# Third layer's attention: scores and maxima over the whole array, with zero-padded queries of each head

## The edit

In layer 2 the queries of each head get a buffer of 128 partitions of their own (`head_q[2]`), set to zero once; the 24 rows of the head (three parts of 8) are loaded at the partitions at which the keys of that head lie in `k_stack`, which now holds 4 x 24 rows, and then ones. Maxima contract over 96 rows, scores over 97, the last of which holds the negated maximum. Each query stack is filled by four DMAs rather than one. The rows of constants in DRAM and the DMAs that set them are gone. In layer 3 the row of the maximum moves from 96 to 120, the ones beside it come from a memset rather than from a DMA, and the matmuls contract over 120 and 121 rows. VectorE's memsets at the start of the two stages change with it, and the load times of the stacks within a chunk are spread out.

```diff
@@ -164,7 +164,7 @@
         results = {l: nc.dram_tensor(f"results{l}", [TRASH + TOKENS + 4 * P, P], F32).ap() for l in TOP}
 
 
-        head_rows = nc.dram_tensor("head_rows", [2, HEADS, 4, 8, CHUNK], HALF).ap()
+        head_rows = nc.dram_tensor("head_rows", [2, HEADS, 3, 8, CHUNK], HALF).ap()
 
         x = sb("x", [P, ALL, P])
         xd = sb("xd", [P, ALL, ROW])
@@ -285,7 +285,6 @@
         rotated = prob[:, 2, :]
         shared_h = probT
         cT3 = oT[:, 1, :]
-        q_stack = qT[:, 0:2, :].rearrange("p a c -> p (a c)").bitcast(HALF).rearrange("p (g c) -> p g c", g=4)
         k_stack = kT[:, :, :].rearrange("p a c -> p (a c)").bitcast(HALF).rearrange("p (g c) -> p g c", g=4)
         nm_rows = xnT[0:4, 0:SEQ].bitcast(HALF).rearrange("p (b c) -> p b c", b=2)
         nm_own = nm16[:, :, :].rearrange("p b (q a h) -> p b a q h", a=2, h=2)
@@ -310,10 +309,13 @@
 
         far_stacks = load2[:, :].bitcast(HALF)
         near_stacks = qT[:, :, :].rearrange("p a c -> p (a c)").bitcast(HALF)
-        head_q = [stack4(far_stacks[:, 0:2048]), stack4(far_stacks[:, 4096:6144]), stack4(near_stacks[:, 0:2048]),
-                  stack4(kT[:, :, :].rearrange("p a c -> p (a c)").bitcast(HALF))]
-        head_k = [stack4(far_stacks[:, 2048:4096]), stack4(far_stacks[:, 6144:8192]), stack4(near_stacks[:, 2048:4096]),
-                  stack4(region[:, 3072:4096].bitcast(HALF))]
+        tail_stack = stack4(region[:, 3072:4096].bitcast(HALF))
+        head_q = {2: [stack4(near_stacks[:, 0:2048]), stack4(near_stacks[:, 2048:4096]), tail_stack,
+                      stack4(prob_flat[:, 0:1024].bitcast(HALF))],
+                  3: [stack4(far_stacks[:, 0:2048]), stack4(far_stacks[:, 4096:6144]), stack4(near_stacks[:, 0:2048]),
+                      stack4(kT[:, :, :].rearrange("p a c -> p (a c)").bitcast(HALF))]}
+        head_k3 = [stack4(far_stacks[:, 2048:4096]), stack4(far_stacks[:, 6144:8192]),
+                   stack4(near_stacks[:, 2048:4096]), tail_stack]
         xd_flat = xd[:, :, :].rearrange("p t c -> p (t c)")[:, 0:PIECES * P]
 
 
@@ -346,7 +348,6 @@
         w1_high = sem("w1_high")
         w1_low = sem("w1_low")
         w3_prep = sem("w3_prep")
-        blank_put = sem("blank_put")
         rows_put = [sem("q_rows_put"), sem("k_rows_put")]
         stack_set = sem("stack_set")
         stack_in = [sem(f"stack{g}_in") for g in range(4)]
@@ -466,8 +467,10 @@
         DOWN_AT = {10: 0, 11: 1, 12: 2, 13: 3}
         PREPARE = range(2, 10)
         LEAD = {2: 6, 3: 4}
-        REFILL = {2: 2, 3: 4}
+        REFILL = {2: 5, 3: 4}
         HEAD0 = 96
+        OWN_ROWS = 24
+        MAX_ROW = {2: 4 * OWN_ROWS, 3: HEAD0 + OWN_ROWS}
 
         def ahead(layer, p, more):
 
@@ -580,13 +583,7 @@
                 low_made = {2: (0, 1), 3: (0, 6)}[layer]
                 rope_made = (5, 11)
                 rope = kept[layer]["q"][0], kept[layer]["k"][0]
-                if layer == 2:
-                    sp.wait_ge(stack_set, 1)
-                    for kind in range(2):
-                        sp.dma_start(head_rows[kind][:, 0, kind:8, :],
-                                     k_stack[0:(8 - kind) * HEADS, 0, :]).then_inc(blank_put, 16)
-                    sp.dma_start(head_rows[1][:, 0, 0, :], q_stack[0:HEADS, 0, :]).then_inc(blank_put, 16)
-                    sp.wait_ge(blank_put, 48)
+                sp.wait_ge(stack_set, layer - 1)
 
                 def put_rows(n, kind):
 
@@ -595,7 +592,7 @@
                             sp.wait_ge(stack_in[g], stack_count(layer, n))
                     proj_read_v.wait(sp, stage, n, low_made[kind])
                     for b, plane in enumerate(planes[kind]):
-                        sp.dma_start(head_rows[kind][:, b + 1, :, :], parts[:, plane, :]).then_inc(rows_put[kind], 16)
+                        sp.dma_start(head_rows[kind][:, b, :, :], parts[:, plane, :]).then_inc(rows_put[kind], 16)
 
                 def load_heads(n, g, kind):
 
@@ -603,31 +600,35 @@
                         s_full.wait(sp, stage, n - 1, 8 * g + 7)
                     if layer == 3:
                         proj_read_v.wait(sp, stage, n, rope_made[kind])
-                        sp.dma_start((head_q, head_k)[kind][g][0:HEAD0, :, :],
+                        sp.dma_start((head_q[3], head_k3)[kind][g][0:HEAD0, :, :],
                                      rope[kind][0:HEAD0, :].rearrange("p (o c) -> p o c", o=1)
                                      .broadcast_to([HEAD0, 4, CHUNK])).then_inc(stack_in[g], 16)
                     sp.wait_ge(rows_put[kind], put_count(layer, n + 1))
                     own = head_rows[kind][4 * g:4 * g + 4]
-                    if layer == 2:
-                        sp.dma_start((q_stack, k_stack)[kind][:, g, :], own.rearrange("j b e c -> (j b e) c"))\
+                    if layer == 3:
+                        sp.dma_start((head_q[3], head_k3)[kind][g][HEAD0:HEAD0 + OWN_ROWS, :, :],
+                                     own.rearrange("j b e c -> (b e) j c")).then_inc(stack_in[g], 16)
+                    elif kind:
+                        sp.dma_start(k_stack[0:4 * OWN_ROWS, g, :], own.rearrange("j b e c -> (j b e) c"))\
                             .then_inc(stack_in[g], 16)
                     else:
-                        sp.dma_start((head_q, head_k)[kind][g][HEAD0:P, :, :], own.rearrange("j b e c -> (b e) j c"))\
-                            .then_inc(stack_in[g], 16)
+                        for j in range(4):
+                            sp.dma_start(head_q[2][g][OWN_ROWS * j:OWN_ROWS * (j + 1), j, :],
+                                         own[j].rearrange("b e c -> (b e) c")).then_inc(stack_in[g], 16)
 
                 def send_rows(i, e):
 
                     g, b = e // 2, e % 2
                     nm_turned.wait(sp, stage, i, e)
                     own = slice(SEQ * b, SEQ * (b + 1))
-                    dst = q_stack[0:P:GROUP, g, own] if layer == 2 else head_q[g][HEAD0:HEAD0 + 1, :, own]
-                    sp.dma_start(dst, nm_rows[:, b, :]).then_inc(nm_in[b], 16)
+                    row = MAX_ROW[layer]
+                    sp.dma_start(head_q[layer][g][row:row + 1, :, own], nm_rows[:, b, :]).then_inc(nm_in[b], 16)
 
                 both = ((0, 0), (0, 1), (1, 0), (1, 1), (2, 0), (2, 1), (3, 0), (3, 1))
                 put_at = {2: {2: 0, 4: 1}, 3: {4: 0, 6: 1}}[layer]
-                next_at = {2: {6: both[0:2], 8: both[2:4], 12: both[4:6]},
+                next_at = {2: {6: both[0:2], 8: both[2:3], 9: both[3:4], 12: both[4:5], 13: both[5:6]},
                            3: {7: both[0:1], 9: both[1:2], 11: both[2:3], 13: both[3:4], 14: both[4:5], 15: both[5:6]}}[layer]
-                last_at = {2: {0: both[6:8]}, 3: {0: both[6:7], 2: both[7:8]}}[layer]
+                last_at = {2: {0: both[6:7], 1: both[7:8]}, 3: {0: both[6:7], 2: both[7:8]}}[layer]
                 first_at = {0: both[4:6], 2: both[6:8]}
 
                 for kind in range(2):
@@ -1370,25 +1371,18 @@
                             proj_read_v.wait(pe, stage, i, 7)
                             values(i, misc, w3v, lambda t: cT3[:, t * P:(t + 1) * P])
 
-                def head(g, jj, h):
+                def own_tiles(a):
+
+                    return a.rearrange("p (a c) -> p a c", c=P)[:, 0:3:2, :]
+
+                def twice(a):
+
+                    return a.rearrange("p (o c) -> p o c", o=1).broadcast_to([P, 2, P])
+
+                def rows_of(g, jj, h, n):
 
                     j = 2 * jj + h
-                    return slice(GROUP * j, GROUP * (j + 1))
-
-                def own_tiles(a):
-
-                    return a.rearrange("p (a c) -> p a c", c=P)[:, 0:3:2, :]
-
-                def twice(a):
-
-                    return a.rearrange("p (o c) -> p o c", o=1).broadcast_to([P, 2, P])
-
-                def rows_of(g, jj, h):
-
-                    if layer == 2:
-                        r = head(g, jj, h)
-                        return q_stack[r, g, :], k_stack[r, g, :]
-                    return head_q[g][:, 2 * jj + h, :], head_k[g][:, 2 * jj + h, :]
+                    return head_q[layer][g][0:n, j, :], k_stack[0:n, g, :] if layer == 2 else head_k3[g][0:n, j, :]
 
                 nm_bank = [misc[0:4, 0:P], misc[0:4, P:SEQ]] if layer == 2 else                     [duo[0:4, 0, LINE:CHUNK], duo[0:4, 1, LINE:CHUNK]]
 
@@ -1412,7 +1406,7 @@
                     q0, k0 = SEQ * b, SEQ * b
                     for qt in range(2):
                         for h in range(2):
-                            q, k = rows_of(g, jj, h)
+                            q, k = rows_of(g, jj, h, MAX_ROW[layer])
                             mm(duo[:, h, P * qt:P + SEQ * qt], q[:, q0 + P * qt:q0 + P * qt + P], k[:, k0:k0 + P + P * qt],
                                qt == 0, False)
                     for h in range(2):
@@ -1430,7 +1424,7 @@
                             u = 2 * p + h
                             if kt == 0:
```

(22 more changed lines are left out.)

## The computation

```python
def _L2_attn_ref(x, w_qkv, w_out):        # x: [16, 256, 128], 16 heads of 8 features
    qkv = jnp.einsum('bsi,oi->bso', x, w_qkv)
    q, k, v = jnp.split(qkv, 3, axis=-1)
    q, k, v = (to_heads(q), to_heads(k), to_heads(v))
    logits = jnp.einsum('bhsd,bhtd->bhst', q, k) * (1.0 / math.sqrt(8))
    logits = jnp.where(tril_mask, logits, neg_inf)
    probs = jax.nn.softmax(logits, axis=-1)
    out = jnp.einsum('bhst,bhtd->bhsd', probs, v)
    return jnp.einsum('bsi,oi->bso', out.transpose(0, 2, 1, 3).reshape(B, S, 128), w_out)
```

## Where the time went without the edit

| what | value |
|---|---|
| median of 3 runs | 2572.56 us |
| the profiled execution's own time | 2563.02 us |
| its span | 2561.1 us |
| PE busy over the span | 1926.5 us (75%) |
| DVE, ACT, POOL busy over the span | 61%, 51%, 45% |
| `L2121` (one in each step of maxima), 1240 to 1500 us | 78 |
| the same, 1900 to 2200 us | 76 |
| PE busy in 1344 to 1408 us (layer 2's attention) | 58.52 us of 64 |
| PE busy in 1984 to 2048 us (layer 3's attention) | 52.58 us of 64 |

### One profiled run, no edit

How to read it: one execution, slowest core, us unless ns; L and a number is a source line. 1 busy time by engine, 2 the same in 40 slices (tenths; PEclk the granted TensorE clock), 3 DMA queues, 4 the chain that set the end, 5 groups by cost and what they waited for, 6 DMA issues and landing times.

```text
span 2561.1 us, 61860 instructions
## 1 busy us (share of the span) xinstructions
PE 1926.5 (75%) x21198; PEld 1285.9 (50%) x21199; DVE 1557.2 (61%) x3642; ACT 1300.0 (51%) x2667; POOL 1140.6 (45%) x921
## 2 busy tenths in 40 slices
PE   1553899899999688625999999682478877876993
PEld 0223566666666566522444444462255555554662
DVE  2236788787888788764444444576555555553775
ACT  0231577676777555302555555550166666665552
POOL 0003577674555233311764455342066664442552
PEclk9785899999999999955555565795689889997997
DMA  8900000020000111211211112121243333330224
GB/s 225 171 2 0 12 18 17 18 78 4 2 2 2 37 45 46 73 41 47 59 43 34 34 43 84 30 58 41 59 108 97 97 94 79 84 83 12 63 63 125
DMA packets 168827, 142.85 MB, mean 56 GB/s; under 512 B 16408, under 2 KB 155000, under 8 KB 168608
## 3 DMA queue, kind: packets, MB, share of 16 engines
q1 hardware_dynamic: 154944, 111.69, 17.9%
q0 software_dynamic: 11584, 23.91, 2.8%
q10 hardware_dynamic: 2080, 4.19, 0.5%
HBM read 62.04 MB, written 52.28 MB: 45 GB/s over the span
## 4 chain that ended last, share of the span: by engine, by line
PE 44%; DVE 19%; issue 12%; ACT 11%; POOL 9%; DMA 2%; DVEq 1%; SPq 1%; ACTq 0%; POOLq 0%
PE duo L1150 11%; PE mo L1150 8%; PE misc L1150 7%; PE ob L1150 7%; POOL v L765 6%; PE acc L1150 6%; ACT v L1020 3%; PE pt L1150 3%; ACT v L1019 2%; DVE nmax L2234 2%; DVE v L1933 2%; ACT L1019 2%; DVE region L2237 1%; ACT L1026 1%; DVE x L2003 1%
## 5 line engine op out<-in xcount | busy, mean ns | idle before, releaser
L765 POOL TENSOR_TENSOR v<-v 128x768 f16<-128x768 f32 x256 | 420.2, 1642 | 519.0 <-ACT v L1020 517.5
L760 POOL TENSOR_TENSOR v<-v 128x512 f16<-128x512 f32 x256 | 290.5, 1153 | 259.9 <-DVE region L2237 259.7
L787 POOL DMA_INDIRECT results<-probT,dest_no x202 | 218.2, 1080 | 325.4 <-ACT probT L819 285.2
L1150 PE MATMUL ob<-wm,v 128*128 128x9 f16 (+1 forms) x5856 | 258.2, 180 | 116.1 <-POOL v L765 94.6
L1150 PEld LDWEIGHTS ob<-wm,v 128*128 128x128 f16 x5856 | 216.7, 100 | 202.3 <-issue 95.0
L2120 DVE TENSOR_REDUCE nm<-duo 128x2 f16<-128x256 f32 x256 | 108.8, 425 | 332.1 <-PE duo L1150 332.1
L1019 ACT ACTIVATE v<-mo 128x384 f32<-128x384 f32 x352 | 174.2, 495 | 192.8 <-PE mo L1150 188.4
L1091 ACT ACTIVATE v<-mo 128x512 f32<-128x512 f32 x256 | 153.4, 599 | 161.1 <-PE mo L1150 161.1
L2234 DVE TENSOR_REDUCE nmax<-duo 128x2 f32<-128x512 f32 x256 | 164.9, 686 | 85.8 <-PE duo L1150 85.8
L1150 PE MATMUL duo<-kT,wm 128*128 128x256 f16 x1212 | 171.8, 279 | 54.7 <-DVE kT L1921 29.2
L1020 ACT ACTIVATE v<-mo 128x384 f16<-128x384 f32 x352 | 175.5, 499 | 0.0
(11 more groups left out here) (286 smaller groups left out, 4300.0 us busy)
## 6 DMA issues: line engine op xcount, KB each, us to landing
prob<-slot_rows SPq DMA_DIRECT2D x101, 130.0 KB, 2.2
head_rows<-v SPq DMA_DIRECT2D x96, 128.0 KB
load<-wm SPq DMA_DIRECT2D x32, 384.0 KB, 3.7
qT<-results SPq DMA_DIRECT2D x40, 256.0 KB, 3.1
qT<-head_rows SPq DMA_DIRECT2D x48, 128.0 KB, 2.1
qT<-wm SPq DMA_DIRECT2D x16, 384.0 KB
slot_rows<-prob SPq DMA_DIRECT2D x4, 1300.0 KB, 22.0
kT<-head_rows SPq DMA_DIRECT2D x40, 128.0 KB, 2.5
```

The source lines that it names most:

```text
L760: pool.tensor_tensor(p16[:, p % 2, h, 1, :], p32[:, h, :], p16[:, p % 2, h, 0, :], ALU.subtract)\
L765: pool.tensor_tensor(p16_2[:, p % 2, 1, :], p32_2[:, p % 2, :], p16_2[:, p % 2, 0, :], ALU.subtract)\
L787: pool.indirect_dma_start(out=results[layer], out_offset=bass.IndirectOffsetOnAxis(ap=dest_no[:, 2 * b + t:2 * b + t + 1], axis=0), in_=y_ ...
L1150: return pe.matmul(dst, lhsT, rhs, start=start, stop=stop)
```

## Timing with the edit

The kernel needs nearly the same time, 0.22% less.

The kernel with the change takes 2563.97 us, the median of 19 runs (2558.88 to 2575.97), against 2572.2 us (19 runs, 2563.5 to 2575.15) for the kernel before in the same rounds. The ratio is 0.9978, 95% interval [0.9968, 0.9988]: 0.22% faster, about 6 us (the medians lie 8.2 us apart), where 57 us were forecast. The profiled executions lie closer together, 2561.49 us after against 2563.02 us before, because the profile of before is one of its shortest executions.

What follows compares the result with a forecast made beforehand. The prediction took TensorE's 1.2 GHz clock in layer 2's attention as on the limiting path: 64 us saved, some 7 us taken back, leaving 57 us, so 2515 us, between 2480 and 2575 us.

Steps and rivals of the forecast that it cites:

- That layer 2's attention is bound by a TensorE at 1.2 GHz: Layer 2's attention: TensorE, busy 58.5 of 64 us at clock 0.55, almost always 1.2 GHz, has its clock on the path.
- the room for it that was forecast: Layer 2's attention: ScalarE and GpSimd, busy 34 and 32 of 64 us, can follow the shorter step.
- If full rows bring layer 2 the clock of layer 3: Layer 2 reaches about 0.89; maxima save 0.40 us a step, scores about 0.2, so 0.3 a step off the chain.
- The sum of 64 us: Layer 2's loop: 0.3 us a step off the chain plus 0.2 from projections, over 128 steps of 3.33 us.
- the 0.2 us a step that the sum gave to the projections: Layer 2's steps: the projections' time is halved, giving another 0.2 us a step.
- Memsets and layer 3: Memsets, stretches still at 1.2 GHz and four DMAs per query stack together take back some 7 us; no layer 3 cost priced.
- The other side, slower at 2625 us: Layer 2's clock stays 0.55; lost overlap costs 0.26 us for maxima, 0.2 for scores, 0.4 on the path; slower 0.19.

## Afterwards

### Why the prediction was mostly wrong: the direction held, the size did not

The forecast was 2515 us, 57 us below the kernel before; the kernel with the change came out 6 to 8 us below it, within the range of 2480 to 2575 us but near its upper end. In what follows a stage's loop runs from its first maxima to its last addition into x, and its setup from its first memset to its first maxima; layer 2's loop took 436.23 us before.

**Main cause.** The change makes layer 2's score and maxima matmuls contract over 96 and 97 rows, and with that the granted clock over the stage's loop rose from 0.55 to 0.71 only, not to the 0.89 of layer 3, whose matmuls then had 128 rows. With the same instructions over 127 and 128 rows the clock was 0.86, the loop 387.24 us rather than 412.67, and the time 2537.59 us instead of 2563.97. That is 26 of the some 50 us of gain that did not come. Layer 3's half of the change took more of it: alone it made the kernel before 0.32% slower, about 8 us. Layer 2's longer setup took 3.8 us, and the sum for the loop was itself some 10 us too large.

**That layer 2's attention is bound by a TensorE at 1.2 GHz: right.** The loop became 23.6 us shorter as the clock rose to 0.71, 49.0 us at 0.86, and 54.6 us at 0.92, where two more matmuls a step, put into TensorE's wait for GpSimd, had brought it there (2528.06 us in all). ScalarE and GpSimd had the room for it that was forecast: at 0.92 they were busy for 227 and 245 of 381.63 us.

**"If full rows bring layer 2 the clock of layer 3": the step that failed.** The prediction read the two stages as 32 rows against all rows, and did not count the rows that the diff gives: three parts of 8 for four heads are 96, and a 97th. Of the 127 steps in layer 2 (the length of a step is the time between the ends of successive GpSimd products), 44 lay wholly at 2.4 GHz, with a median of 2.83 us, 54 wholly at 1.2 GHz, with 3.13 us, and 29 at both. The prediction gave the whole stage the higher clock and took 64 us off the loop, of which 23.6 came. Of the missing 40, 25 came back at a clock of 0.86 and 31 at 0.92, on either side of the 0.89 that was forecast.

**The sum of 64 us: right in kind, some 10 us too large.** At the clocks 0.86 and 0.92 the loop saved 0.38 and 0.43 us a step, not 0.5. The step that the sum ends at, 2.83 us, was reached: it is the mean at 0.92. The step that it starts from was too long: 3.33 us is the mean of a stretch of 260 us, and the mean over the whole stage is 3.26 us. That is 8 us over 128 steps. No run shows singly the 0.2 us a step that the sum gave to the projections.

**Rows are not all of it.** With 96 and 97 rows and the two added matmuls the clock was 0.92; the same two matmuls in the kernel before, with 32 rows a head, brought it only to 0.60 and cost 0.31%. Both the rows and the added matmuls moved the clock here, and neither alone explains it. The Trainium skill's page "TensorE: Matmul & The Clock Gate", Part 1, "What's actually happening", says that the throttled state is the default and that activity releases it. The trace agrees for the added matmuls (0.71 to 0.92). In the kernel before, a TensorE busy for 388 of 436 us was not released (0.55), so here a busy share alone did not decide it; what does is open.

**Memsets and layer 3: left out or too small.** The setups, in which the new memsets lie, became 3.8 us longer in layer 2 and 5.3 us in layer 3, where four of 1.76 us run one after another with nothing else on VectorE between them. In layer 3 the prediction saw only a moved row. Its matmuls went from 128 to 120 and 121 rows, and in the traces the clock of the loop went from 0.88 and 0.89 to 0.86 and 0.87; over 127 and 128 rows it was 0.89 again. That is worth about 4.3 us, after the scatter of the next paragraph is taken off.

**What scatters in layer 3.** A VectorE subtraction of two SBUF operands takes 0.68 us alone and up to 2.60 us beside a GpSimd product; in the chunk looked at TensorE then idles 3.57 us rather than 1.84, and in all eight traces such a step takes about 8.1 us rather than 4.6. Three of the seven chunks that can have it had it in the profile of before, five in that of the change. The Trainium skill's page "SBUF — State Buffer", "Who interferes with whom", says that a VectorE instruction with two SBUF inputs contends with a GpSimd instruction that reads SBUF; the trace agrees, the subtraction ending 0.55 us after the product, and in another chunk the product taking 1.79 us rather than 1.63. The kernel before with only two matmuls added in layer 2 had five such steps too, and both profiles with only three were 7 to 9 us shorter than the median of their kernels. So the difference of two steps is more likely scatter than the work of the change; this is not shown directly.

**The other side, slower at 2625 us: too dear.** The clock did not stay at 0.55. And a step at 1.2 GHz without the overlap costs little: a round of two steps took 6.12 us against 5.90, 0.11 us a step rather than the 0.4 of the prediction. The chain of waits passes the maxima and the scores once in two steps, and there they grew from 0.97 to 1.09 us and from 0.77 to 0.87, which is the whole 0.22 us. The prediction had priced the maxima at 1.23 us, from a piece of layer 3 that came after a gap; directly behind averages, as in layer 2, layer 3 showed 1.10 us.

**The sum as measured.** From the profiles: -23.6 us in layer 2's loop, +3.8 and +5.3 us in the two setups, +11.6 us in layer 3's loop, of which about 7 us are the two more long steps. Without those the four come to -9.8 us; the timed ratio of 0.9978 is about -6 us, and the medians lie 8.2 us apart.

### What to carry to other kernels

A stage whose TensorE is nearly always busy at 1.2 GHz is worth a look at the rows over which its matmuls contract: here padding the contraction with zeros from 97 to 128 rows cost no instruction and gave 26 us. When a clock is read off a neighbouring stage, compare the exact rows and the work of both before pricing with it. When a small part of a change touches another stage, cut both traces at the same events and sum the stages: two opposite differences of 20 and 17 us were hidden here behind a span that moved by 1.7 us. When one execution is compared with another, see first where each lies among the times of its kernel.

### What was not expected of the hardware

- Rows that hold only zeros in one operand count: 31 more of them in layer 2's score and maxima matmuls raised the granted clock from 0.71 to 0.86.
- Work whose result nothing reads made the kernel faster: two matmuls of 256 columns a step, in a wait, took 36 us off (2563.97 to 2528.06 us), at a clock of 0.92.
- Layer 2's loop in the kernel before has TensorE busy for 388.14 of 436.23 us at a clock of 0.55; with the two matmuls added, 415.52 of 446.72 us at 0.60. A busy TensorE was not a fast one.
